# A perceiver layer on one core: the front half of the finish placed among the running sums, and a softmax with one exponential per head

## The diff under test

In self attention VectorE no longer writes the shifted scores; it makes `-scale * maximum` as a bias. ScalarE takes the exponential straight from PSUM, one instruction per head with that head's bias, and accumulates the denominator in the same instruction. The score banks are therefore free when the exponentials are done, not when VectorE has subtracted. In the finish the order of steps is rewritten: the front half of group x+1 goes between the running sums of group x, the experts of group x-1 are spread over the whole body, and the PSUM banks are shared out anew (one bank for `up` and one for `down` for most steps, two of their own for the sums). The late part gets buffers, semaphores and a normaliser of its own (`m0`, `mT`, `late_norms`).

```diff
@@ latent_self_attention @@
+        bias = sb("bias", [P, 2, H])
...
                             dve.wait_ge(scored, x * pairs + (p + 1))
                             sc = ps[:, 2 * (p % 2):2 * (p % 2) + 2, :].rearrange("p k (h t) -> p (k h) t", t=S)
                             step(nc.vector.tensor_reduce(mx[:, p % 2, :], sc, AX.X, ALU.max))
-                            tt(prob[:, p, :, :], sc, spread(mx[:, p % 2, :], [P, H, S]), ALU.subtract).then_inc(shifted, 1)
+                            nc.vector.tensor_scalar(bias[:, p % 2, :], mx[:, p % 2, :], -SCORE_SCALE, None, ALU.mult).then_inc(shifted, 1)
                         elif stage == "normalise":
                             dve.wait_ge(exped, x * pairs + (p + 1))
-                            step(nc.vector.tensor_reduce(den[:, p % 2, :], prob[:, p, :, :], AX.X, ALU.add))
                             step(nc.vector.reciprocal(rden[:, p % 2, :], den[:, p % 2, :]))
                             tt(prob[:, p, :, :], prob[:, p, :, :], spread(rden[:, p % 2, :], [P, H, S]), ALU.mult).then_inc(normed, 1)
...
                             act.wait_ge(shifted, x * pairs + (p + 1))
-                            act.activation(prob[:, p, :, :], prob[:, p, :, :], ACT.Exp, scale=SCORE_SCALE).then_inc(exped, 1)
+                            for h in range(H):
+                                last = act.activation(prob[:, p, h, :], ps[:, 2 * (p % 2) + h // 8, S * (h % 8):S * (h % 8) + S], ACT.Exp,
+                                                      bias=bias[:, p % 2, h:h + 1], scale=SCORE_SCALE, accum_out=den[:, p % 2, h:h + 1])
+                            last.then_inc(exped, 1)
...
@@ in the TensorE program: before items, before scores of pair p >= 2 (and before the first query of the next stage)
-                                    pe.wait_ge(shifted, x * pairs + pairs)
+                                    pe.wait_ge(exped, x * pairs + pairs)
...
-                                pe.wait_ge(shifted, x * pairs + (p - 1))
+                                pe.wait_ge(exped, x * pairs + (p - 1))
...
@@ finish_tokens @@
-        added = sb("added", [P, GT, C])
         xo2 = sb("xo2", [P, 2, GT, C])
         n0 = sb("n0", [P, GT, C])
         nT = sb("nT", [P, GN])
-        hT = sb("hT", [P, GN])
-        hT_parts = sb("hT_parts", [P, 2, GN], F16)
+        mT = sb("mT", [P, GN])
+        hT = nT
+        hT_parts = sb("hT_parts", [P, 2, 2, GN], F16)
...
+        m0 = w["inverse"].spread.rearrange("p (i c) -> p i c", i=GT)
...
-        norms = Norms(nc, sb, var_ready, rstd_ready, 3, "f")
-        TURNS = 4
+        norms = Norms(nc, sb, var_ready, rstd_ready, 2, "f")
+        late_norms = Norms(nc, sb, late_var_ready, late_rstd_ready, 1, "g")
...
-        RING, SUMS, TURN = 4, 6, 7
+        UP, DOWN, RING, HALVES, SUMS, TURN = 0, 1, 2, 4, 6, 7
...
-        up = lambda *ns: [("up", n) for n in ns]
-        down = lambda e: [("down", e)]
-        several = lambda kind, *ns: [(kind, n) for n in range(*ns)]
-        halves = lambda *ns: [("sum", n, h) for n in range(*ns) for h in range(2)]
-        T1 = [("t1", q, q) for q in range(3)]
-        T2 = [("t2", q, q + 3) for q in range(5)]
-        OPENING = several("proj", GT) + [("keep",)] + T1 + T2
-        late = lambda e: [("late", e)]
-        BODY = [("moments", 0)] + late(6) + [("apply", 0)] + late(7) + [("turn", 0), ("logits",)] + several("hid", FT) + late(8) + [("mlp",)]
-        BODY += [("moments", 1)] + several("proj", GT) + [("apply", 1), ("keep",), ("turn", 1), ("next",)]
-        BODY += several("qkvz", GT) + up(0, 1) + [("prev",)] + up(2, 3)
-        BODY += halves(0, 1) + up(4, 5) + halves(1, 2) + up(6, 7) + halves(2, 3) + down(0) + halves(3, 4) + up(8, 9) + halves(4, 5) + down(1)
-        BODY += halves(5, 6) + up(10, 11) + halves(6, 7) + down(2) + halves(7, 8) + [("y",)] + up(12, 13) + [("turn", 2)]
-        BODY += down(3) + [("lin",), ("moments", 2)] + up(14, 15) + down(4) + [("apply", 2)] + up(16, 17)
-        BODY += [("turn", 3), ("low",)] + down(5)
-        TAIL = late(6) + late(7) + [("logits",)] + late(8) + up(0, 1, 2, 3)
+        up = lambda *ns: [("up", -1, n) for n in ns]
+        down = lambda e: [("down", -1, e)]
+        this = lambda kind, *arg: [(kind, 0) + arg]
+        then = lambda kind, *arg: [(kind, 1) + arg]
+        halves = lambda n: [("sum", 0, n, h) for h in range(2)]
+        T1 = [("t1", 0, q, q) for q in range(3)]
+        T2 = [("t2", 0, q, q + 3) for q in range(5)]
+        several = lambda kind, *ns: [(kind, 1, n) for n in ns]
+        FRONT = several("proj", *range(GT)) + then("keep") + T1 + T2 + then("moments", 0) + then("power", 0) + then("added") + then("apply", 0)
+        FRONT += then("turn", 0) + several("hid", *range(FT)) + then("mlp") + then("moments", 1) + then("power", 1) + then("apply", 1)
+        FRONT += then("turn", 1) + then("next") + several("qkvz", *range(GT))
+        BODY = this("prev") + [("logits", -1)] + halves(0) + then("proj", 0) + halves(1) + then("proj", 1) + up(0)
+        BODY += halves(2) + then("added") + then("proj", 2) + up(1) + halves(3) + then("proj", 3) + up(2)
+        BODY += halves(4) + then("keep") + then("moments", 0) + up(3) + down(0) + halves(5) + then("power", 0) + then("apply", 0) + up(4) + down(1) + up(5)
+        BODY += halves(6) + then("turn", 0) + several("hid", 0, 1) + halves(7) + several("hid", 2, 3) + this("y") + then("mlp")
+        BODY += up(6) + this("turn", 2) + down(2) + up(7) + this("lin") + then("moments", 1) + then("power", 1) + up(8) + down(3)
+        BODY += then("apply", 1) + this("moments", 2) + up(9) + then("turn", 1) + this("power", 2) + down(4) + up(10) + several("qkvz", 0, 1)
+        BODY += up(11) + down(5) + this("apply", 2) + several("qkvz", 2, 3) + up(12) + then("next") + this("turn", 3) + up(13) + down(6) + this("low")
+        BODY += up(14, 15) + down(7) + up(16, 17) + down(8)
+        TAIL = [("logits", -1)] + up(0, 1, 2, 3)
         TAIL += [s for e in range(NX) for s in down(e) + up(*range(2 * e + 4, min(2 * e + 6, 2 * NX)))]
         EXPERTS = ("up", "down", "logits")
-        AHEAD = ("proj", "keep")
 
         def program():
 
-            for step in OPENING:
-                yield step[0], 0, None, step[1:]
+            for kind, at, *arg in FRONT:
+                yield kind, 0, arg
             for x in range(GROUPS):
-                for kind, *arg in BODY:
-                    if kind == "late":
-                        if x >= 2:
-                            yield "down", None, x - 2, arg
-                    elif kind in AHEAD:
-                        if x < GROUPS - 1:
-                            yield kind, x + 1, None, arg
-                    elif kind not in EXPERTS or x:
-                        yield kind, x, x - 1, arg
-            for kind, *arg in TAIL:
-                if kind == "late":
-                    yield "down", None, GROUPS - 2, arg
-                else:
-                    yield kind, None, GROUPS - 1, arg
+                for kind, at, *arg in BODY:
+                    if 0 <= x + at < GROUPS:
+                        yield kind, x + at, arg
+            for kind, at, *arg in TAIL:
+                yield kind, GROUPS - 1, arg
+
+        def up_bank(y, n):
+            return UP if n % 2 or (n < 6 and y < GROUPS - 1) else HALVES + 1
+
+        def down_bank(y, e):
+            return HALVES if e % 2 and (e > 2 or y == GROUPS - 1) else DOWN
+
+        def turn_bank(done):
+            return (UP, DOWN, HALVES, HALVES + 1)[done % 4]
...
-                for x in range(1, GROUPS):
-                    sp.wait_ge(added_ready, x)
-                    sp.dma_start(x0[:, :, :], xv[:, x * GT:x * GT + GT, :]).then_inc(x0_in, 16)
-                    if x >= 2:
-                        store(x - 2)
-                store(GROUPS - 2)
-                store(GROUPS - 1)
+                for y in range(GROUPS):
+                    store(y)
...
-                            tt(four(prods[:, 512 * half:512 * half + 512]), four(ps[:, RING + half, :]), qs, ALU.mult).then_inc(sums_read, 1)
+                            tt(four(prods[:, 512 * half:512 * half + 512]), four(ps[:, HALVES + half, :]), qs, ALU.mult).then_inc(sums_read, 1)
...
+                            if n < 2:
+                                pe.wait_ge(norm_ready, x * 2 + (n + 1))
+                                if x:
+                                    pe.wait_ge(q2_ready, x)
+                                    pe.wait_ge(mT_ready, (x - 1) * 2 + n)
+                            else:
+                                pe.wait_ge(late_ready, x * 2 + (n - 1))
+                                if x < GROUPS - 1:
+                                    pe.wait_ge(nT_ready, x * 2 + n + 1)
...
```

More of the change, by code:

```diff
@@ L852, in walk @@
                             if (stage, p) == ("query", 0):
-                                pe.wait_ge(shifted, GROUPS * pairs)
+                                pe.wait_ge(exped, GROUPS * pairs)
```

(95 more changed lines are left out.)

58 lines of the change are left out of this document (32 added, 26 removed).

## The program it belongs to

```python
# self attention (a1) and cross attention (a2), 16 heads of 32
a = softmax(q @ k.T * D ** -0.5)          # self attention: masked after the softmax
x_out = x + (a @ v) @ li1_w + li1_b
return x_out + gelu(_ln(x_out) @ li2_w + li2_b) @ li3_w + li3_b
# linear attention, 16 heads of 8
O1 = Q . cumsum(K (x) V)                  # over the tokens
E = x[:, 1:] - O1[:, :-1]
O2 = q2 . cumsum(k2 (x) E);  y = lin(O1 + O2, Wp, bp)
# experts
h = _ln(x);  probs = softmax(h @ router_w.T)
out = x + shared(h) + sum_e gate[e] * expert_e(h)      # silu between two products
```

## The kernel as it stood

| what | value |
|---|---|
| median of 3 runs | 1613.96 us (1613.91 to 1614.03) |
| the profiled execution, its span | 1614.86 us, 1613.1 us |
| busy share of the span | PE 89%, DVE 66%, ACT 45%, POOL 35% |
| granted TensorE clock, mean | 0.956 |

### One profiled run, no edit

One profiled execution on the slowest core, in us unless ns is written; L12 is line 12 of the kernel. 1 busy time (PEld: TensorE's weight loads), 2 busy tenths in 40 slices (PEclk: granted clock), 3 DMA queues, 4 the chain that ended last, 5 costly groups with the idle time before them and its releaser, 6 DMA issues. The chain is left out here.

```text
span 1613.1 us, 26195 instructions
## 1 busy us (share of the span) xinstructions
PE 1432.4 (89%) x10361; PEld 694.8 (43%) x10361; DVE 1062.5 (66%) x2094; ACT 726.4 (45%) x872; POOL 562.7 (35%) x449
## 2 busy tenths in 40 slices
PE   4687776598999999999999999999999885989798
PEld 3455445233333333333333333333333452566557
DVE  8667878677866666566566576576565047577574
ACT  1445543244455555555555555545554321333334
POOL 5213216233564434434434335335342023314130
PEclk9989888699999999999999999999999897999999
DMA  7000000031021121022022021121120000000000
GB/s 127 1 1 1 0 0 22 29 79 44 25 54 36 33 54 46 23 55 51 18 55 50 25 55 44 29 51 44 29 50 8 21 8 7 1 1 14 7 1 14
DMA packets 75780, 48.84 MB, mean 30 GB/s; under 512 B 39432, under 2 KB 66704, under 8 KB 75664
## 3 DMA queue, kind: packets, MB, share of 16 engines
q1 hardware_dynamic: 73776, 47.23, 12.2%
q10 hardware_dynamic: 1888, 0.01, 0.1%
HBM read 30.04 MB, written 1.18 MB: 19 GB/s over the span
## 5 line engine op out<-in xcount | busy, mean ns | idle before, releaser
L1426 ACT ACTIVATE cross_expd<-banks 128x1024 f32<-128x1024 f32 x384 | 386.7, 1023 | 411.5 <-PE banks L1494 409.8
L1511 PE MATMUL banks<-cross_expd,keys 128*64 128x512 f32 (+1 forms) x1664 | 399.5, 603 | 6.8 <-ACT cross_expd L1426 1.0
L1494 PE MATMUL banks<-ahead_q,ahead_ctx_T 64*128 64x512 f16 x3072 | 388.2, 378 | 4.0 <-DMA ahead_q<-ahead_max_rows 2.0
L1106 DVE TENSOR_REDUCE ahead_part_max<-banks 128x1 f32<-128x512 f32 x256 | 175.7, 686 | 195.2 <-PE banks L1053 194.0
L1494 PEld LDWEIGHTS banks<-ahead_q,ahead_ctx_T 64*128 64x128 f16 x3072 | 152.7, 94 | 154.0 <-DMA ahead_q<-ahead_max_rows 27.5
L1511 PEld LDWEIGHTS banks<-cross_expd,keys 128*64 128x64 f32 (+1 forms) x1664 | 106.8, 136 | 184.7 <-issue 151.1
L1107 DVE TENSOR_REDUCE ahead_part_max<-banks 128x1 f32<-128x512 f32 x256 | 174.1, 680 | 0.0
L957 POOL TENSOR_TENSOR keys<-keys,context_mean 128x832 f32<-128x832 f32 x32 | 50.6, 1581 | 343.7 <-DVE context_mean L990 343.6
L1053 PE MATMUL banks<-ahead_ctx_T,ahead_q 64*128 64x512 f16 (+1 forms) x1024 | 151.6, 331 | 15.8 <-DVE ahead_part_max L1107 11.2
L966 POOL TENSOR_TENSOR context_rstd<-context_var,minus_half 128x13 f32<-128x13 f32 x32 | 77.7, 2427 | 171.9 <-DVE context_var L996 171.8
L1053 PEld LDWEIGHTS banks<-ahead_ctx_T,ahead_q 64*128 64x128 f16 x1024 | 42.6, 94 | 209.7 <-DVE ahead_part_max L1107 102.3
(11 more groups left out here) (255 smaller groups left out, 2011.4 us busy)
## 6 DMA issues: line engine op xcount, KB each, us to landing
ahead_q<-keys SPq DMA_DIRECT2D x120, 128.0 KB, 2.4
keys<-in_ctx SPq DMA_DIRECT2D x32, 384.0 KB
keys<-inverse_rows SPq DMA_DIRECT2D x64, 128.0 KB, 3.0
prep_x<-in_x SPq DMA_DIRECT2D x4, 256.0 KB, 4.3
li_a<-in_L_xattn_a_li_w SPq DMA_DIRECT2D x4, 256.0 KB, 4.2
ahead_q<-ahead_max_rows SPq DMA_DIRECT2D x64, 2.0 KB
attended<-in_L_ffn_expert_w SPq DMA_DIRECT2D x1, 1024.0 KB, 6.9
inverse_den<-attended SPq DMA_DIRECT2D x64, 2.0 KB, 2.0
```

The costliest lines, as they stand in the source:

```text
L1106: reduce(part_max[:, k, 0:1], bank, AX.X, ALU.max).then_inc(done, 1)
L1426: act.activation(expd[:, e:e + 2, 512 * (j % 2):512 * (j % 2) + 512], two, ACT.Exp, scale=SCORE_SCALE / QUERY_SCALE).then_inc(exp_done, 1)
L1494: last = nc.tensor.matmul(ps[:, SCORE + 2 * k + r, :], ctx_T[rows, slot_of(i), at:at + P], q[rows, slot_of(i), 512 * half:512 * half + 512 ...
L1511: last = nc.tensor.matmul(ps[CY * half:CY * half + CY, SUM, :], ctx_n[0:m, slot_of(i), j, :], expd[0:m, k, 512 * half:512 * half + 512], s ...
```

## Measured

The kernel now needs 3.0% more time.

The changed kernel takes 1663.64 us (median of 4, 1662.65 to 1664.34) against 1613.99 us before: ratio 1.0305, interval 1.0287 to 1.0323. The profiled execution after has a span of 1660.9 us, 47.8 us more than before. Cut at the first product of the finish (1278.31 us before, 1306.52 after), 28.2 us of that arose ahead of it, all but 0.5 us between the first scores of self attention and the finish, and 19.6 us in the finish, which grew from 334.8 to 354.4 us.

The account below looks back on a forecast made before the run. The prediction took ScalarE's exponentials to bound self attention, and VectorE to pace the finish's sums with gaps on TensorE, its busiest engine. It summed 1614 + 16 - 22 = 1608 us, range 1575 to 1640.

Parts of the forecast that it names:

- 16 us lost in self attention: Self attention, four groups: ScalarE takes over the path; likeliest 4 us lost a group, together 16 us slower.
- 22 us gained in the finish: Finish: front half put among the sums hides 7 us in each of three periods; 22 us gained, between 6 and 36.
- the chain of waits: Finish: shows sums and front half in series, 50.2 us between sums and 22.5 us of sums, period 72.7.
- up to 22.5 us a period: Finish: most that the front half can hide among the sums, in each of the three periods.
- a third of it, 7 us: Finish: share of 22.5 us a period taken as hidden, as TensorE is busiest and both parts' waits share one order.
- the mechanism: Self attention: sixteen exponentials in a row per pair, 16 to 26 us a group, make ScalarE take over the path.
- the price of a head: Self attention: one 64-column exponential with bias and sum takes 0.25 to 0.40 us, estimated from a 128x32 one at 229 ns.
- 4 us forecast: Self attention: likeliest loss per group, from no loss at the low end to about 12 us.
- the 9.7 us that VectorE saved by the forecast: Self attention: two of VectorE's four passes per pair, subtraction and denominator, go away; 9.7 us a group.
- The strongest way to the other side: Exponentials take 0.4 us, self attention loses some 45 us, finish gives back only 22: 1637 us; slower overall had 0.42.
- a range that lets the gain there begin at 6 us: Finish: gain put between 6 and 36 us, so no loss there was allowed for.
- the extremes of the forecast's own terms: Worst ends: about 12 us lost in each of four self attention groups, only 6 us gained in the finish.

## Review

### Why the prediction was wrong

The forecast was 1608 us, from 16 us lost in self attention and 22 us gained in the finish. Measured were 1663.6 us: about 28 us lost in self attention and about 20 us lost in the finish. Both the time and the side are missed. The larger part of the loss is the softmax, sixteen exponentials a pair in a row on ScalarE: with the softmax put back alone the kernel took 1636.5 us, 27 us less. The larger error of the forecast is the finish, a gain of 22 us that came as a loss of 20.

**The main cause in the finish: TensorE had little free time to put the front half into.** The forecast said that in the running sums VectorE sets the pace and TensorE has gaps, so that up to 22.5 us a period could be hidden, and took a third of it, 7 us. That step failed. It was read from the chain of waits, which shows only who came last; the busy times of the same stretches in the kernel before were not read. They say (stretch, length, busy time of TensorE, its weight loads, VectorE; the granted clock is the first number behind the last bracket):

```profile
1398.00:1422.00 24.00, 22.03 (x96) 12.39 (x96) 22.40 (x36) 7.65 (x13) 11.42 (x6) 1.00 0.00 1
1422.00:1442.00 20.00, 14.91 (x114) 13.60 (x115) 15.12 (x52) 5.36 (x9) 3.24 (x3) 0.94 0.00 1
1442.00:1468.40 26.40, 26.40 (x212) 18.25 (x213) 11.29 (x37) 9.48 (x12) 5.24 (x3) 0.92 0.08 21
```

Among the sums TensorE was busy 22.0 of 24 us, because the experts of the group before already stood there, nearly as much as VectorE (22.4), and in the front half 26.4 of 26.4. Over the whole period of 72.7 us it was busy 65.2, so 7.5 us were free, and the forecast counted on 7 of them. (The sums were also read too short: their first product stands at 1468.40 us and not at 1472.70, so they take 26.8 us.) The next period had 12.5 us free, with no projection in it, and the first, group 0's, 21.9. The new order put the front half among the sums and most of the experts behind them. A gain is seen where no experts were: group 0's stretch fell from 68.9 to 59.6 us, 1.9 us of it by `up` products that now stand later.

**What turned this into a loss was where the experts went.** Pushed to the end of the body, each `down` product stood right behind its own `up` products and waited for ScalarE's silu: 13.8 us of waits that the kernel before did not have. And the last group, which has no next front half, kept an order made for one: its stretch grew from 72.8 to 91.0 us, nearly as much as the whole finish lost. With the down products one expert later alone the kernel took 1646.3 us, with a body of its own for the last group alone (and two idle banks for its experts) 1646.4 us, each 17 us less; some 4 us of either go with a higher granted clock in the first stretch of the finish (0.89 instead of 0.76). With both, and the softmax as before, it took 1615.0 us against 1613.8, no difference that can be told, and the finish 331.3 us against 334.8. So the loss is shown to be the experts' place. That the interleaving would gain clearly once this is mended was expected too, and it did not. The stretches of the two middle groups came out at 77.5 us each against 72.7 and 71.9, but the second had taken over 11 us of work and waiting from other stretches, and the first ran at a granted clock of 0.91 against 0.95; the same order of it took 71.2 us at full clock. Like for like, then, the middle groups neither lost nor clearly gained.

**In self attention the mechanism and the price of a head were right, and the sum was too small.** One exponential of 64 columns with its accumulated sum was put at 0.25 to 0.40 us, and it takes 0.29. ScalarE takes over the path, as forecast. The mis-sized term is what a group loses, 4 us forecast against 7.0 on average (28.2 us over four groups; 58.1 to 65.2 us from the third to the fourth). ScalarE's sixty-four heads, with the gelus and table loads between, stretched the part from the first scores to the last exponential from 21.8 to 31.2 us. Of the 9.7 us that VectorE saved by the forecast (making the bias took 1.2 of them) only 2.3 us came back in the rest of the group, because VectorE then waited, over the four groups 38.2 us for scores and 27.6 us for exponentials. That the row on ScalarE is the cause, and not the score banks that are held longer, is shown by one run and by the time at which scores are used. With the banks held but the row shortened by the readings of the sums, from 4.65 to 3.4 us a pair, the groups fell to 61.3 us apart and the kernel to 1645.8 us. And in the group of these figures the third pair's scores, which do wait for the banks, lay ready with their bias for 8.1 us before ScalarE took them. A run with the banks free early stayed at 65.3 us, but there the row also began 2.4 us later and was 3.2 us a group shorter (0.24 us a head from SBUF), so by itself it decides nothing. With the shorter row the groups are still 3.2 us further apart than before; the row is then still 3.4 us a pair instead of 1.06.

The Trainium skill, page "ScalarE: Activation LUTs", section "Rules for kernel authors", gives about 0.3 us for an ACTIVATE with a bias by pointer and 0.83 ns an element. By an estimate from that page a head of 64 columns takes 0.35 us. The traces decide, and are lower: the first exponential of a row is recorded with 0.31 us, and in a row, where records overlap, a head takes 0.21 us without the sum (3.39 us for sixteen) and 0.29 us with it.

**The strongest way to the other side** was seen only in half: slower self attention at 0.4 us a head. That the finish itself could lose was not among the cases, and a range that lets the gain there begin at 6 us could not hold the time: even 48 us lost and 6 gained, the extremes of the forecast's own terms, give 1656 us, which already lies outside its stated 1575 to 1640. The Trainium skill, page "Perfetto Trace Analysis", section "Optimization Strategy", says that interleaving may help where the most contended engine changes between regimes. By the rows above it changed less than the forecast took it to: VectorE was ahead of TensorE among the sums (22.4 against 22.0 of 24 us), TensorE alone was full in the front half (26.4 of 26.4 us), and so TensorE was nearly full in both.

### What to carry to other kernels

Before one stage is put among another, read the busy time of the limiting engine in both stretches: a chain that names another engine does not show free time, and 7.5 us of waits in a period of 72.7 bound what can be hidden there, whatever the chain says. When two orders are compared stretch by stretch, count the products in each stretch first: here 128 of them had changed their stretch and looked like a loss of 7 us. An order made to fill gaps needs a version for the first and the last pass, and a product should stand at least one step behind the one whose activation it needs. Splitting one wide activation into sixteen narrow ones multiplies the time of that engine (1.06 to 4.65 us here); what it frees elsewhere counts only if the other engine was still last afterwards.

### What the runs showed of the hardware that was not expected

Reading an accumulated sum is an instruction of its own on ScalarE: 256 records beside 256 exponentials. With it a head takes 0.29 us from PSUM with a bias and 0.24 us from SBUF without one; which of the two makes the difference was not tried. The mean durations in the records (385 and 278 ns) add up to more than twice that pitch, since neighbours overlap; along one row of 32 heads the exponential's record grew from 0.30 to 0.50 us at an unchanged pitch.

The same order of the finish ran in 349.5 to 354.4 us in four profiles. Its first stretch, with the same instructions, took 44.6 us at a mean granted clock of 0.89, 46.3 at 0.85 and 49.1 at 0.76 (1.00 is the upper of its two levels, 1.2 and 2.4 GHz, all the time); differences of some 4 us in that stage are therefore not to be put down to an edit without looking at the clock.
